# A decoder layer's fp4 rounding: the power of two taken from a scaled absolute value on ScalarE, and the third norm's deviation multiplied in after the rounding

**Trace summary.** The page is one execution under the profiler, slowest core; times in us unless marked ns, Lnnn a source line. Parts: engine busy times, 40 slices in busy tenths (PEclk is TensorE's granted clock), DMA queues, the critical chain, the costliest instruction groups (busy, mean ns, idle before and its releaser), DMA issues.

```text
span 355.1 us, 6518 instructions
## 1 busy us (share of the span) xinstructions
PE 262.0 (74%) x1790; PEld 135.5 (38%) x1790; DVE 286.5 (81%) x1137; ACT 175.4 (49%) x327; POOL 194.6 (55%) x374
## 2 busy tenths in 40 slices
PE   1530487798889668777868797999888878866774
PEld 0320142245343233435434353454543443544353
DVE  5550986668897785898899999899999685898982
ACT  5340055487765764552656556455655642432311
POOL 5300014555835654463468766556766864878672
PEclk9995555569998996896998989889999998989956
DMA  7029800026040143021000450040000000000001
GB/s 207 19 84 232 189 1 1 3 96 175 4 90 3 48 157 65 3 61 32 1 2 23 154 103 8 2 97 10 2 10 0 26 0 9 7 1 10 1 0 37
DMA packets 20836, 17.50 MB, mean 49 GB/s; under 512 B 1921, under 2 KB 20225, under 8 KB 20801
## 3 DMA queue, kind: packets, MB, share of 16 engines
q1 hardware_dynamic: 20272, 16.50, 18.5%
q10 hardware_dynamic: 528, 0.59, 0.7%
HBM read 9.62 MB, written 7.34 MB: 48 GB/s over the span
## 4 chain that ended last, share of the span: by engine, by line
DVE 35%; PE 31%; issue 15%; POOL 8%; ACT 5%; DMA 3%; SPq 1%; POOLq 0%; DVEq 0%; ACTq 0%
DVE summed L861 6%; PE mxp L1136 5%; PE pvp L1171 4%; DVE space L753 3%; PE st L1160 3%; PE mxp L1069 3%; POOL rstd L454 2%; DVE space L786 2%; DVE space L775 2%; POOL space L468 2%; DVE space L781 2%; PE misc L1242 2%; DVE rmax L861 2%; DVE stats L739 2%; PE misc L1226 2%
## 5 line engine op out<-in xcount | busy, mean ns | idle before, releaser
L861 DVE CUSTOM_DVE_ANT_0 summed<-mxp,causal 128x512 bf16<-128x512 f32 (+3 forms) x256 | 114.2, 479 | 23.1 <-PE mxp L1136 22.6
L649 ACT ACTIVATE probs<-st 128x1024 f32<-128x1024 f32 (+1 forms) x96 | 84.0, 875 | 19.8 <-PE st L1160 19.6
L1136 PE MATMUL mxp<-ks,qs 48*128 48x512 bf16 (+3 forms) x256 | 39.2, 343 | 39.2 <-DVE rmax L861 25.3
L461 POOL TENSOR_SCALAR_AFFINE_SELECT probs<-probs 128x256 f32<-128x256 f32 x128 | 48.3, 414 | 20.5 <-ACT probs L649 20.5
L1171 PE MATMUL pvp<-probs,va 128*32 128x128 f32 (+3 forms) x512 | 47.9, 470 | 0.0
L561 ACT ACTIVATE space<-misc 128x128 f32<-128x128 f32 (+3 forms) x78 | 24.1, 327 | 42.8 <-PE misc L1235 16.1
L1160 PE MATMUL st<-qs,ks 50*128 50x512 bf16 (+3 forms) x256 | 38.0, 336 | 4.8 <-ACT probs L649 3.6
L1136 PEld LDWEIGHTS mxp<-ks,qs 48*128 48x128 bf16 x256 | 11.4, 97 | 59.4 <-DVE rmax L861 30.4
L468 POOL TENSOR_TENSOR space<-space 128x128 f32<-128x128 f32 (+2 forms) x33 | 25.1, 761 | 14.5 <-DVE space L786 14.5
L449 POOL TENSOR_SCALAR var<-mv 128x1 f32<-128x1 f32 (+1 forms) x36 | 8.4, 237 | 39.9 <-DVE mv L746 39.7
L454 POOL TENSOR_TENSOR rstd<-var,halfneg 128x1 f32<-128x1 f32 (+1 forms) x36 | 24.4, 680 | 2.5
(11 more groups left out here) (196 smaller groups left out, 563.1 us busy)
## 6 DMA issues: line engine op xcount, KB each, us to landing
parts_dram<-parts SPq DMA_DIRECT2D x8, 384.0 KB, 2.6
qs<-parts_dram SPq DMA_DIRECT2D x16, 192.0 KB, 3.9
ks<-parts_dram SPq DMA_DIRECT2D x16, 192.0 KB, 4.2
parts_dram<-parts SPq DMA_DIRECT2D x8, 256.0 KB, 2.9
xin<-in_x SPq DMA_DIRECT2D x4, 256.0 KB, 5.9
parts_dram<-parts SPq DMA_DIRECT2D x8, 128.0 KB, 3.0
out<-outr SPq DMA_DIRECT2D x16, 64.0 KB, 1.6
qs<-nrows SPq DMA_DIRECT2D x32, 4.0 KB
```

Source lines behind the costliest of these rows:

```text
L461: last = g.affine_select(out=m, in_=m, compare_op=ALU.is_ge, fill=0.0, base=0, pattern=[[0, 2], [1, P]], channel_multiplier=-1)
L649: nc.scalar.activation(probs[n % 2][:, 2 * pair:2 * pair + 2, 512 * k:512 * k + w], st2[:, :].rearrange("p (h q) -> p h q", h=2)[:, :, 0:w ...
L861: last = v.tensor_tensor_reduce(out=summed[:, m % 2, e * w:(e + 1) * w], in0=mxp[m % 3][:, e * w:(e + 1) * w], in1=causal[:, S - w:S], sca ...
L1136: last = mm(units[r][:, e * w:(e + 1) * w], qs[rows, c, i * P:(i + 1) * P], ks[rows, c, 0:w], start=True, stop=True)
```

**Old kernel.**

| | before |
|---|---|
| median of 3 executions | 357.11 us |
| the three executions | 353.5, 358.14, 357.11 us |
| span of the profiled execution | 355.1 us |
| mean granted TensorE clock | 0.848 |
| VectorE busy | 286.5 us (81%) |
| TensorE busy | 262.0 us (74%) |
| GpSimd busy | 194.6 us (55%) |
| ScalarE busy | 175.4 us (49%) |
| shares of the chain that ended last | DVE 35%, PE 31%, issue 15%, POOL 8%, ACT 5% |

**Task.**

```python
def fp4_quant_dequant(x):                       # BLOCK = 16
    xb = x.reshape(shape[:-1] + (shape[-1] // BLOCK, BLOCK))
    scale = jnp.max(jnp.abs(xb), axis=-1, keepdims=True) / 6.0
    scale = jnp.maximum(scale, jnp.float32(1e-12))
    xn = xb / scale
    idx = jnp.searchsorted(_MID, jnp.abs(xn))   # _MID = 0.25 0.75 1.25 1.75 2.5 3.5 5.0
    q = _GRID[idx] * jnp.sign(xn) * scale       # _GRID = 0 0.5 1 1.5 2 3 4 6
    return q.reshape(shape)
def fp4_linear(x, w):
    return jnp.einsum('bsk,nk->bsn', fp4_quant_dequant(x), fp4_quant_dequant(w))
def _layernorm(x, axis=-1, eps=1e-05):
    return (x - m) / jnp.sqrt(v + eps)          # m, v: mean and variance of the row

x = x + attention(_layernorm(x), ...)
x = x + cross_attention(_layernorm(x), ctx_768, ...)
z = _layernorm(x)                               # the third norm
h = jax.nn.silu(fp4_linear(z, w_gate)) * fp4_linear(z, w_up)   # 352 wide
x = x + fp4_linear(h, w_down)
```

**Change tried.** In each of the three fp4 roundings (128 columns of a row tile, 352 columns of a row tile, once the weights) VectorE's mask of the exponent bits goes. In its place ScalarE writes |norm| times a constant just under 2^22, and VectorE's clamp becomes one maximum with 1.25 x 2^22. The third norm subtracts only the mean; its rounding steps work on the undivided rows, and the deviation is multiplied into the block scales by a new GpSimd step, `scalex`, ahead of `dqx`. The ticks of the steps from `xn3` to `gate` are moved up by 8 to 11.

```diff
@@ -21,7 +21,9 @@
 EPS = 1e-5
 SCALE = float(HD) ** -0.5
 XSCALE = float(XD) ** -0.5
-ROUND = 1.5 * 2.0 ** 22
+STEEP = 2.0 ** 22 * (1.0 - 2.0 ** -20)
+FLOOR = 1.25 * 2.0 ** 22
+TINY = 1e-12 * EPS ** 0.5
 BIT_DOWN = 1.0 - 2.0 ** -24
 NEG = -1.0e30
 SPLIT = 6 * HD
@@ -69,22 +71,22 @@
 ROW_AT = {"attT_mm": 39, "attT": 45, "o_mm": 43, "x1": 47, "stats2": 49, "mv2": 53, "var2": 41, "rstd2": 45, "x1b": 33,
           "xn2": 74, "xn2T_mm": 108, "xn2T": 99, "sim": 112, "xmax": 112, "xsh": 115, "xexp": 115, "xden": 127, "xrden":
           134, "xprob": 119, "xprobT_mm": 160, "xprobT": 152, "xo": 163, "x2": 172, "stats3": 175, "mv3": 180, "var3":
-          167, "rstd3": 168, "xn3": 194, "maxx": 198, "scalex": 203, "recipx": 205, "normx": 195, "expx": 214, "clampx":
-          216, "sumx": 217, "roundx": 206, "dqx": 211, "dqxT_mm": 232, "dqxT": 228, "gate": 240, "tanh": 246, "gated":
-          248, "up": 261, "hid": 261, "maxh": 264, "scaleh": 267, "reciph": 269, "normh": 257, "exph": 283, "clamph":
-          286, "sumh": 290, "roundh": 282, "dqh": 283, "dqhT_mm": 313, "dqhT": 311, "down": 320, "outr": 326, "out": 383}
+          167, "rstd3": 168, "xn3": 183, "maxx": 187, "stepx": 192, "recipx": 194, "normx": 184, "scalex": 185, "magx": 204, "clampx": 205,
+          "sumx": 206, "roundx": 195, "dqx": 200, "dqxT_mm": 221, "dqxT": 217, "gate": 229, "tanh": 246, "gated":
+          248, "up": 261, "hid": 261, "maxh": 264, "scaleh": 267, "reciph": 269, "normh": 257, "magh": 284, "clamph": 286,
+          "sumh": 290, "roundh": 282, "dqh": 283, "dqhT_mm": 313, "dqhT": 311, "down": 320, "outr": 326, "out": 383}
 ROW_AT_END = {"attT_mm": 43, "attT": 43, "o_mm": 61, "x1": 63, "stats2": 69, "mv2": 73, "var2": 65, "rstd2": 68, "x1b":
               91, "xn2": 83, "xn2T_mm": 88, "xn2T": 85, "sim": 100, "xmax": 101, "xsh": 106, "xexp": 113, "xden": 124,
               "xrden": 127, "xprob": 119, "xprobT_mm": 158, "xprobT": 149, "xo": 163, "x2": 167, "stats3": 169, "mv3":
-              171, "var3": 161, "rstd3": 165, "xn3": 184, "maxx": 187, "scalex": 191, "recipx": 194, "normx": 180,
-              "expx": 203, "clampx": 208, "sumx": 213, "roundx": 200, "dqx": 201, "dqxT_mm": 228, "dqxT": 221, "gate":
+              171, "var3": 161, "rstd3": 165, "xn3": 175, "maxx": 178, "stepx": 182, "recipx": 185, "normx": 171, "scalex": 172,
+              "magx": 194, "clampx": 199, "sumx": 204, "roundx": 191, "dqx": 192, "dqxT_mm": 219, "dqxT": 221, "gate":
               237, "tanh": 232, "gated": 246, "up": 260, "hid": 261, "maxh": 266, "scaleh": 273, "reciph": 274, "normh":
-              433, "exph": 287, "clamph": 288, "sumh": 290, "roundh": 464, "dqh": 476, "dqhT_mm": 468, "dqhT": 305,
+              433, "magh": 287, "clamph": 288, "sumh": 290, "roundh": 464, "dqh": 476, "dqhT_mm": 468, "dqhT": 305,
               "down": 477, "outr": 461, "out": 339}
 ROW_FIRST = [501, 601, 701, 801, 901, 1001, 1101, 1201, 1300, 1400, 1499, 1600, 1634, 1636, 1648, 1681]
 
 SET_UP_AT = [-6, 3, 155, 194, 209, 227, 254, 272, 331, 355, 392]
-WEIGHT_AT = {"max": 28, "scale": 69, "recip": 173, "norm": 177, "exp": 219, "clamp": 251, "sum": 269, "round": 229,
+WEIGHT_AT = {"max": 28, "scale": 69, "recip": 173, "norm": 177, "mag": 219, "clamp": 251, "sum": 269, "round": 229,
              "dq": 283}
 START, END = -T, T * (NSLOT + 6)
 
@@ -227,10 +229,11 @@
         rstd3 = sb("rstd3", [P, R])
         xn3 = late([P, R, DM])
 
+        stepx = sb("stepx", [P, R, DM // BLK])
         scalex = sb("scalex", [P, R, DM // BLK])
         recipx = sb("recipx", [P, R, DM // BLK])
         normx = late([P, R, DM])
-        expx = late([P, R, DM])
+        magx = late([P, R, DM])
         dqx = late([P, R, DM])
         dqxT = late([P, R, P])
         tanh = late([P, R, FF])
@@ -491,15 +494,23 @@
                     variance(mv3, var3, "3_d", slice(r, r + 1), k)
                 if step == "rstd3":
                     deviation(var3, rstd3, "3_d", slice(r, r + 1), k)
+                if step == "scalex":
+
+                    wait(pool, "stepx_d", k + 1)
+                    wait(pool, "rstd3_d", k + 1)
+                    wait(pool, "dqx_d", k - R + 1)
+                    g.tensor_tensor(scalex[:, r, :], stepx[:, r, :], rstd3[:, r:r + 1].to_broadcast([P, DM // BLK]),
+                                    ALU.mult).then_inc(s["scalex_d"], 1)
                 if step == "normx":
                     wait(pool, "recipx_d", k + 1)
                     wait(pool, "dqx_d", k - R + 1)
                     g.tensor_tensor(blocks(normx[:, r, :]), blocks(xn3[:, r, :]), spread(recipx[:, r, :], BLK),
                                     ALU.mult).then_inc(s["normx_d"], 1)
                 if step == "roundx":
-                    round_off(normx[:, r, :], expx[:, r, :], "sumx_d", "roundx_d", k)
+                    round_off(normx[:, r, :], magx[:, r, :], "sumx_d", "roundx_d", k)
                 if step == "dqx":
                     wait(pool, "dqxT_mm", k - R + 1)
+                    wait(pool, "scalex_d", k + 1)
                     scale_back(normx[:, r, :], scalex[:, r, :], dqx[:, r, :], "roundx_d", "dqx_d", k)
                 if step == "normh":
                     wait(pool, "reciph_d", k + 1)
@@ -564,6 +575,9 @@
                              (beta[:, :], L0_attn_ln_beta.rearrange("(p a) -> p a", a=1)),
                              (cos[:, :], rope_cos), (sin[:, :], rope_sin), (wo[:, :], L0_attn_W_o)):
                 act.dma_start(dst, src).then_inc(s["attn_w_loaded"], 16)
+            def magnitude(norm, mag):
+                return nc.scalar.activation(mag, norm, ACT.Abs, scale=STEEP)
+
             def high_part(b, side):
                 n = 2 * b + side
                 wait(act, "roped_d", n + 1)
@@ -683,6 +697,13 @@
                     act.wait_ge(s["dqxT_mm"], k + 1)
                     wait(act, "up_mm", k - R + 1)
                     copy(dqxT[:, r, :], banks[bank_of(k, 1)][:, 0:P]).then_inc(s["dqxT_d"], 1)
+                if step == "magx":
+                    act.wait_ge(s["normx_d"], k + 1)
+                    wait(act, "roundx_d", k - R + 1)
+                    magnitude(normx[:, r, :], magx[:, r, :]).then_inc(s["magx_d"], 1)
+                if step == "magh":
+                    act.wait_ge(s["normh_d"], k + 1)
+                    magnitude(tanh[:, r, :], gated[:, r, :]).then_inc(s["magh_d"], 1)
                 if step == "tanh":
                     act.wait_ge(s["gate_mm"], k + 1)
                     wait(act, "dqh_d", k - R + 1)
@@ -719,6 +740,9 @@
                         max_rows(n)
                 for b, step in due_batches.get(tick, ()):
                     project(b, step)
+                if "mag" in due_weights.get(tick, ()):
+                    act.wait_ge(s["w_norm"], 1)
+                    magnitude(wnorm[:, :], wexp[:, :]).then_inc(s["w_mag"], 1)
                 if tick - 2 in SET_UP_AT:
                     if SET_UP_AT.index(tick - 2) == 1:
 
@@ -769,16 +793,10 @@
                 wait(dve, scale_name, n + 1)
                 v.reciprocal(recip, scale).then_inc(s[recip_name], 1)
 
-            def exponent(norm, expo, norm_name, exp_name, n):
-
-                wait(dve, norm_name, n + 1)
-                v.tensor_scalar(expo.bitcast(i32), norm.bitcast(i32), 0x7F800000, None, ALU.bitwise_and)\
-                    .then_inc(s[exp_name], 1)
-
-            def rounding(expo, exp_name, clamp_name, n):
-
-                wait(dve, exp_name, n + 1)
-                v.tensor_scalar(expo, expo, 1.0, ROUND, ALU.max, ALU.mult).then_inc(s[clamp_name], 1)
+            def floor(mag, mag_name, clamp_name, n):
+
+                wait(dve, mag_name, n + 1)
+                v.tensor_scalar(mag, mag, FLOOR, None, ALU.max).then_inc(s[clamp_name], 1)
 
             def add_rounding(norm, expo, clamp_name, sum_name, n):
 
@@ -840,10 +858,8 @@
                     block_scale(wscale[:, :], "w_max", "w_scale", 0)
                 if step == "recip":
                     block_recip(wscale[:, :], wrecip[:, :], "w_scale", "w_recip", 0)
-                if step == "exp":
-                    exponent(wnorm[:, :], wexp[:, :], "w_norm", "w_exp", 0)
                 if step == "clamp":
-                    rounding(wexp[:, :], "w_exp", "w_clamp", 0)
+                    floor(wexp[:, :], "w_mag", "w_clamp", 0)
                 if step == "sum":
                     add_rounding(wnorm[:, :], wexp[:, :], "w_clamp", "w_sum", 0)
 
@@ -937,22 +953,23 @@
                     row_moments(stats3, mv3, "3_d", [r], k)
                 if step == "xn3":
                     wait(dve, "normx_d", k - R + 1)
-                    norm_rows(x2, xn3, mv3, rstd3, "3_d", [r], k, "xn3_d", [k % RX])
+                    wait(dve, "mv3_d", k + 1)
+                    v.tensor_scalar(xn3[:, r, :], x2[:, k % RX, :], mv3[:, r, 0:1], None, ALU.subtract)\
+                        .then_inc(s["xn3_d"], 1)
                 if step == "maxx":
```

(29 more changed lines are left out.)

**After the run.** The kernel now needs 9.3% more time.

| | before | after |
|---|---|---|
| median | 356.72 us | 387.94 us |
| executions | 353.5 to 358.14 us | 385.09 to 393.84 us |
| ratio, 95% interval | | 1.0932 [1.0871, 1.0993] |
| span of the profiled execution | 355.1 us | 391.8 us |
| VectorE, ScalarE busy | 286.5, 175.4 us | 276.5, 184.8 us |

The ratio is that of the fast executions alone; the two medians stand at 1.088. The profiled execution of the changed kernel took 393.84 us, 1.5% above the median; its trace is read for where engines wait, not for the last per cent. The two profiled spans lie 36.7 us apart, 5.5 us more than the medians.

A forecast was written before the change was run, and what follows sets the result against it. It took VectorE to set the pace in the full slots and a latency chain across all engines to bound the last row tiles. 357.1 - 4.2 - 2.5 = 350.4 us; it predicted 350.5 us, between 344.5 and 357.

The forecast's parts named there:

- 4.2 us in the full slots: Twelve row tiles beside attention: exponent masks leaving VectorE give back 0.35 us each, 4.2 us in all.
- 2.5 us in the last row tiles: Last four row tiles: deviation and its addend, 0.87 us, leave the path from variance to norm; 2.5 us gained in all.
- A rival outcome: ScalarE: absolute value ahead of an exponential stops it and score products; 8 us lost, 358.5 us; no chance of its own.
- 11.1 us of masks: VectorE loses the exponent masks: 7.2 us for 352-wide steps and 3.9 us for 128-wide ones.
- the 464 and 275 ns assumed: ScalarE gains 16 absolute-value passes of about 464 ns and 16 of about 275 ns, 11.8 us, on a half-idle engine.
- GpSimd's step: GpSimd gains 16 small multiplications, estimated at 236 ns each, 3.8 us.
- its own two thirds: VectorE in full slots: neighbouring steps overlap, so some two thirds counts; about a tenth of its time is already waiting.
- the hop to ScalarE: Last row tiles: a ScalarE step of 464 ns replaces a VectorE step of 450 ns and gives nothing back.

**Why the prediction was wrong.**

The prediction said 350.5 us; the kernel took 387.9 us. It priced the instructions one by one and put the change of their places in the engines' orders at nothing.

**Main cause.** In this kernel every engine works through a fixed order, and the change moved the third norm's steps up by 8 to 11 ticks. Three of them now stand ahead of attention work: TensorE's transpose of the rounded rows ahead of the 256-wide row maximum products, ScalarE's copy of it ahead of an attention exponential of about 1 us, and TensorE's gate product ahead of the score product that the next exponential reads. (In the last four row tiles only the transpose moved, by 9 ticks.) Moving these three alone in the old kernel, with every instruction unchanged, gave 382.9 us, 1.080 [1.074, 1.087] times the time before, of a measured 1.093. Putting the same three back in the changed kernel took it from 387.9 to 370.8 us. The last two slots of attention took 29.14 us before and 33.92 us in the changed kernel; with these three moved alone in the old kernel they took 33.96 us, with them put back in the changed one 30.23 us (single executions; between VectorE's casts of the row maxima). It isn't one engine's order: ScalarE's copy alone moved up gave 1.066, TensorE's transpose and gate alone 1.090. In each of them, as in the changed kernel, VectorE's wait for the output projection grew from 8.1 us to about 20 us. By the timeline of a slot that is because the copy that feeds the projection stands on ScalarE behind both delayed exponentials, and VectorE's addition stands ahead of the rest of its work. VectorE's wait for the up product grew too, from 1.4 us to between 4.4 and 8.9 us. In those two slots VectorE was busy 28.97 of 29.14 us before and 28.37 of 33.92 us after.

What the early transpose waits for isn't the same in all of them. In the old kernel with the three steps moved it is GpSimd's rounded rows (11.6 us in 9 waits). In the changed kernel, where the rounding is early as well, it is VectorE's addition behind the down product, which has to read the same bank of PSUM, the memory of TensorE's products, first (9.1 us in 11 waits).

The Trainium skill says of the queues, in PSUM — Partial Sum Buffer, Engine vs sequencer instructions: "ScalarE/VectorE/GpSimdE queues are strict FIFO", and that matrix products start and complete in program order too. The traces agree for ScalarE: in the old kernel with the three steps moved it stood idle 1.87 us in front of the copy, and the attention exponential behind it started 2.46 us after the cross attention's one, where it had been 0.32 us.

**The step that failed.** The sum, 357.1 us before less 4.2 us in the full slots and 2.5 us in the last row tiles, has no term for the moved places. A rival outcome in the prediction did name ScalarE's fixed order, but for the new absolute value, and priced it at 0.5 us in each of 16 slots. In the two slots just named the loss was 4.8 us, 2.4 us a slot, and putting the copy, the transpose and the gate product back took away 3.7 us of it. That rival also let the loss end with the score products; in the traces it went on, through the next exponential and the copy behind it to the output projection and to VectorE.

**The second part of the loss.** With transpose, copy and gate back, moving absolute value, clamp, sum, round and scale back to their old places as well took 370.8 down to 361.5 us. In the two traces the stretch up to the last slot's row maxima got 4.2 us shorter by it, and the stretch behind them 7.0 us, so more of this part lies in the last row tiles than beside attention. How that part splits between VectorE's wait in the clamp and GpSimd's round, which now stands ahead of masks, wasn't tried.

**The work taken off VectorE: right in size, wrong in worth.** 11.1 us of masks were to go; VectorE's busy time fell by 10.0 us. ScalarE's passes took 486 and 309 ns, near the 464 and 275 ns assumed, GpSimd's step 201 ns for 236. The prediction counted 4.2 us of gain in the full slots, 0.35 us for each of twelve row tiles; by its own two thirds of 0.70 us of masks, less a tenth, it would have been 0.42 us a tile and 5.0 us. With the steps from the absolute value to the gate product at their old places, VectorE reached the last slot's cast of row maxima (its last attention work) 3.3 us earlier than before. With the mask back on VectorE besides, it still got there 2.0 us earlier than before. So 1.4 us of the 3.3 can be put down to the masks, a third of the 4.2 us counted; the rest came with the deferred deviation and its early steps. All of these are single executions, and those of the kernel before differ by 4.6 us among themselves. In the total, the kernel with the absolute values on ScalarE took 361.5 us and the one with the masks 360.6 us, both slower than before: the 10 us of work taken off VectorE bought nothing.

**The end stretch: wrong sign.** The prediction gave back 2.5 us for the deviation that leaves the path of the last row tiles (those behind the last slot's cast of row maxima). In fact the stretch behind that last cast was 83.4 us before and 98.1 us in the changed kernel, 89.2 us with the steps from the absolute value to the gate product at their old places, and 86.7 us with the mask on VectorE besides. The moved places cost time here too: with transpose, copy and gate moved alone in the old kernel the stretch took 92.8 us. With all of the change's instructions at the old places it took 92.7 us. The granted clock of these stretches ran from 0.76 in the changed kernel to 0.87, each is one execution, and how the 14.8 us divide among places, hop, deferral and clock stays open. The prediction said that the hop to ScalarE gives nothing back there, and missed that it can cost. The timeline of the changed kernel's last row tile:

```profile
379.45 0.78 POOL L517 TENSOR_TENSOR space<-space,reciph 128x352 f32<-128x352 f32 x1 [0.44 <-DVE reciph L794]
...
382.36 0.55 ACT L572 ACTIVATE space<-mxp 128x256 f32<-128x256 f32 x2 [2.70 <-PE mxp L1250]
382.79 0.49 ACT L579 ACTIVATE space<-space 128x352 f32<-128x352 f32 x1
...
383.31 0.35 DVE L799 TENSOR_SCALAR space<-space 128x352 f32<-128x352 f32 x1 [3.95 <-ACT space L579]
...
389.43 0.29 DVE L1001 TENSOR_TENSOR outr<-mxp,space 128x128 f32<-128x128 f32 x1 [4.61 <-PE mxp L1257]
```

The kernel before, the same steps:

```profile
344.85 0.79 POOL L506 TENSOR_TENSOR space<-space,reciph 128x352 f32<-128x352 f32 x1 [0.59 <-DVE reciph L770]
...
345.67 0.91 DVE L775 TENSOR_SCALAR space<-space 128x352 int32<-128x352 int32 x1 [0.90 <-POOL space L506]
...
346.61 0.34 DVE L781 TENSOR_SCALAR space<-space 128x352 f32<-128x352 f32 x1
...
352.73 0.29 DVE L986 TENSOR_TENSOR outr<-mxp,space 128x128 f32<-128x128 f32 x1 [3.79 <-PE mxp L1242]
```

Before, VectorE's mask follows the norm at once and the clamp starts 1.76 us after the norm's start. After, the absolute value (line 579) is ready to run at about 380.2 us, but ScalarE's order has the two copies of the preceding tile ahead of it, which wait for TensorE; it starts at 382.79 us and the clamp 3.86 us after the norm's start. From that norm to the last addition it is 9.98 us for 7.88 us. From the clamp's start on both took 6.12 us, so all of the 2.1 us more lies ahead of the clamp: it is the hop in the wrong place of ScalarE's order, seen in this tile; that a better place would win it back wasn't tried.

**What to carry to other kernels.**

Where each engine runs a fixed order, a change of the schedule is a change of its own: list for each engine which instructions changed places, and ask of each one moved up whether its input is there and what stands behind it. Moving a side chain's product, copy or transpose ahead of the main loop's exponential can cost more than all the instructions saved. To test such a change, move the places alone in the old kernel, and keep them back in the new one; here these two runs told more than any count of busy time.

**What the runs showed of the hardware.**

A VectorE pass over 128x128 took 0.34 us as the third norm's and 0.88 us as the second norm's, with the same two scalars and the same form. In the trace of the kernel before, the long one starts 0.02 us ahead of a GpSimd pass of 0.79 us and ends 0.07 us behind it. The short one has a GpSimd pass beside it too, but one that starts 0.16 us later:

```profile
213.14 0.88 DVE L753 TENSOR_SCALAR space<-space,mv,rstd 128x128 f32<-128x128 f32 x1
213.16 0.79 POOL L506 TENSOR_TENSOR space<-space,reciph 128x352 f32<-128x352 f32 x1 [0.58 <-DVE reciph L770]
...
216.50 0.34 DVE L753 TENSOR_SCALAR space<-space,mv,rstd 128x128 f32<-128x128 f32 x1
216.66 0.96 POOL L468 TENSOR_TENSOR space<-space 128x352 f32<-128x352 f32 x1 [1.09 <-DVE space L786]
```

The Trainium skill, in SBUF — State Buffer, SBUF: two separate sides, says that VectorE and GpSimd share one pair of ports as an exclusive lock, taken by GpSimd passes and by VectorE passes of certain kinds, that whichever starts first gets the pair, and that the other blocks for the whole instruction. The 0.54 us between the two passes of the same form fits a lock. It doesn't fit the rule on who starts first, if the profile's start times are taken for it: VectorE started first, yet its pass was the long one, and GpSimd's 0.79 us is the mean of its 16 passes of that form. No row shows whether this VectorE pass is of a kind that takes the pair, and no run here took the GpSimd pass away.
